# A graph network's spline layers: 3 of every 32 source-row tiles selected by one-hot products on TensorE

### Which function is being tuned?

```python
def _sconv(x, src, dst, basis, wi, W, R, b):
    z = jnp.einsum('nc,kco->nko', x, W)          # 64 taps of 32 x 32
    msg = 0
    for s in range(8):
        msg = msg + basis[:, s, None] * z[src, wi[:, s]]
    agg = segment_sum(msg, dst) / clip(cnt, 1)
    return agg + x @ R + b

x = _bn(_leaky(_sconv(x, src, dst, ...)) + x, g, be)   # three times, the last without leaky
```

### What does the change do?

In every step of a spline layer on the narrow path, the last tile of quarters 1, 2 and 3 is no longer gathered. Its edges' source numbers are split into a window (number / 16) and a slot (number mod 16). VectorE compares the windows with the partition numbers (`row_hot`), TensorE multiplies the 7 blocks of that by the 7 blocks of `xw` into one PSUM bank, which brings 16 rows per edge, and VectorE masks the right slot and adds the 16 (`picked`). The windows come by one DMA per step, broadcast to all partitions. The tap products of the step before move from all eight chunks to chunks 4 to 7, twice as many after each. The diff, cut to its core:

```diff
+PICKS = (1, 2, 3)
+PICK = 7
...
@@ SyncE
+            def load_picks(n1, i):
+                if path.picks:
+                    if due(n1):
+                        sp.wait_ge(row_hot_ready, PK * n1)
+                    sp.dma_start(row_of[:].rearrange("p k e -> p (k e)"), pick_rows[ds(i, 1), :]
+                                 .to_broadcast([P, PK * P])).then_inc(row_loaded, 16)
...
@@ GpSimd, gather_sources
                     for r in range(QUART):
                         s = QUART * q + r
+                        if q in skip and r == PICK:
+                            continue
                         gather(xg[:, s, :], table, idx[:, s:s + 1]).then_inc(x_in[q], 16)
...
@@ VectorE, l1_step
+                if path.picks:
+                    if due(n1):
+                        dve.wait_ge(pick_out, PK * n1)
+                    v.tensor_tensor(col_hot[:], ids_ps.unsqueeze(1).to_broadcast([P, PK, J]),
+                                    pick_col[:, ds(i, 1), :].rearrange("p o k -> p (o k)").unsqueeze(2)
+                                    .to_broadcast([P, PK, J]), ALU.is_equal).then_inc(col_hot_ready, 1)
+                    dve.wait_ge(row_loaded, 16 * (n1 + 1))
                 for ch in range(8):
                     its = slice(4 * ch, 4 * ch + 4)
+                    if ch % 2 == 0 and ch // 2 < len(path.picks):
+                        k = ch // 2
+                        v.tensor_tensor(row_hot[:, k], row_of[:, k, :].unsqueeze(1).to_broadcast([P, WB, P]),
+                                        rows_ps.unsqueeze(2).to_broadcast([P, WB, P]), ALU.is_equal
+                                        ).then_inc(row_hot_ready, 1)
...
-                    dve.wait_ge(x_in[ch // 2], 16 * QUART * (n + 1))
+                    dve.wait_ge(x_in[ch // 2], arrived1(path, ch // 2, n1 + 1))
+                    if ch % 2 and ch // 2 in path.picks:
+                        k = path.picks.index(ch // 2)
+                        dve.wait_ge(pick_done, PK * n1 + k + 1)
...
+                        v.tensor_tensor(picked[:], ps[:, 6, :].rearrange("p (j c) -> p j c", c=CH),
+                                        col_hot[:, k, :].unsqueeze(2).to_broadcast([P, J, CH]), ALU.mult
+                                        ).then_inc(pick_out, 1)
+                        dve.wait_ge(pick_out, PK * n1 + k + 1)
+                        v.tensor_reduce(xg[:, QUART * (ch // 2) + PICK, :], picked[:].rearrange("p j c -> p c j"),
+                                        AX.X, ALU.add).then_inc(pick_sum, 1)
+                        dve.wait_ge(pick_sum, PK * n1 + k + 1)
...
@@ TensorE
+            def pick_rows_of(l, i, k):
+                n1 = l * STEPS + i
+                pe.wait_ge(row_hot_ready, PK * n1 + k + 1)
+                if due(PK * n1 + k):
+                    pe.wait_ge(pick_out, PK * n1 + k)
...
+                for b in range(WB):
+                    tr = nc.tensor.matmul(ps[:, 6, :], row_hot[:, k, b, :], xw[:, b, :], start=(b == 0), stop=(b == WB - 1))
+                tr.then_inc(pick_done, 1)
...
-                for k in (2 * part8, 2 * part8 + 1):
+                for k in range(4 * part4, 4 * part4 + 4):
...
                 for ch in range(8):
                     item_sums(l, i, ch)
-                    if with_taps:
-                        tap_products(l, i - 1, 1 - par, ch)
+                    if ch % 2 == 0 and ch // 2 < len(path.picks):
+                        pick_rows_of(l, i, ch // 2)
+                    if with_taps and ch >= 4:
+                        tap_products(l, i - 1, 1 - par, ch - 4)
```

More of the change, by code:

```diff
@@ L44 @@
 BANK = 512
-Path = namedtuple("Path", "narrow items steps blocks")
+Path = namedtuple("Path", "narrow items steps blocks picks")
 def sizes(nodes, edges):
@@ L56, in path @@
         steps = -(-items // STEP)
-        return Path(narrow, items, steps, -(-steps * STEP // P))
+        return Path(narrow, items, steps, -(-steps * STEP // P), PICKS if narrow else ())
     return tiles, -(-windows // P), path(True, tiles + 1), path(False, tiles + windows)
@@ L87, in graph_kernel @@
     x_rows = dram("x_rows", [WB * P * J, CH], F32)
+    pick_rows = dram("pick_rows", [NARROW.steps, len(PICKS) * P], F32)
     ctx = ExitStack()
@@ L117, in graph_kernel @@
         w_taps = sb("w_taps", [P, LAYERS, TAPS // 4, CH])
+        PK = len(PICKS)
+        assert NARROW.steps <= P
+        pick_col = sb("pick_col", [P, NARROW.steps, PK])
+        pick_row = sb("pick_row", [P, PK * P])
+        row_of = sb("row_of", [P, PK, P])
+        row_hot = sb("row_hot", [P, PK, WB, P])
+        col_hot = sb("col_hot", [P, PK, J])
+        picked = sb("picked", [P, J, CH])
         tile_of = sb("tile_of", [P, NB])
@@ L223, in graph_kernel @@
         ids_ps = ps[:, 4, 15 * STEP:15 * STEP + J]
+        rows_ps = ps[:, 4, 15 * STEP + J:15 * STEP + J + WB]
         near = ps[:, 5, 0:12 * STEP]
@@ L258, in graph_kernel @@
         sum_ready, sum_done, root_in, root_out = sem("sum_ready"), sem("sum_done"), sem("root_in"), sem("root_out")
+        pick_in, pick_ready, pick_stored = sem("pick_in"), sem("pick_ready"), sem("pick_stored")
+        row_loaded, row_hot_ready, col_hot_ready = sem("row_loaded"), sem("row_hot_ready"), sem("col_hot_ready")
+        pick_done, pick_out, pick_sum = sem("pick_done"), sem("pick_out"), sem("pick_sum")
         x_ready, x_stored, out_ready, out_stored = (sem("x_ready"), sem("x_stored"), sem("out_ready"),
@@ L270, in rows0, with arrived0, arrived1 @@
             return 2 * 16 * path.steps
+        def arrived0(n):
+            return 16 * QUART * n
+        def arrived1(path, q, n1):
+            return arrived0(path.steps) + 16 * (QUART - (q in path.picks)) * n1
         def pairs_end(path):
@@ L291, in sync_program @@
                 sp.dma_start(win_before[0:path.blocks].bitcast(I32), a["first_before"]).then_inc(tables_in, 16)
+                sp.dma_start(pick_row[0:STEPS, :].bitcast(I32), a["pick_src"]).then_inc(pick_in, 16)
+                sp.dma_start(pick_col[:].bitcast(I32), a["pick_src_t"]).then_inc(pick_in, 16)
             else:
@@ L328, in sync_program, with load_indices @@
             rad_table = a["rad"] if path.narrow else rad_items
-            def load_indices(n, i):
+            def load_indices(i, before):
                 for half in range(2):
                     for q in (2 * half, 2 * half + 1):
-                        if due(n):
-                            sp.wait_ge(x_in[q], 16 * QUART * n)
+                        if due(before(q)):
+                            sp.wait_ge(x_in[q], before(q))
                     sp.sem_inc(loads_go, 1)
@@ L392, in sync_program @@
             load_radials(0, 0)
-            load_indices(0, 0)
+            load_indices(0, lambda q: 0)
             load_radials(0, 1)
@@ L399, in sync_program @@
                 store_runs()
+                sp.wait_ge(pick_ready, 2)
+                sp.dma_start(pick_rows[0:STEPS, :], pick_row[0:STEPS, :]).then_inc(pick_stored, 16)
+                sp.wait_ge(pick_stored, 16)
             with sp.Fori(1, STEPS) as i:
                 load_radials(i, 0)
-                load_indices(i, i)
+                load_indices(i, lambda q: arrived0(i))
                 load_radials(i, 1)
@@ L421, in sync_program @@
                     load_meta(base + i, i, coord_table, 0, 3)
-                    load_indices(base + i, i)
+                    load_indices(i, lambda q: arrived1(path, q, l * STEPS + i))
+                    load_picks(l * STEPS + i, i)
                 with sp.Fori(2, STEPS) as i:
                     load_meta(base + i, i, coord_table, 0, 3)
-                    load_indices(base + i, i)
+                    load_indices(i, lambda q: arrived1(path, q, l * STEPS + i))
+                    load_picks(l * STEPS + i, i)
                     load_carry(base + i - 2, i - 2)
@@ L472, in pool_program, with gather_sources @@
                     gather_block(b)
-            def gather_sources(table, n, group_free):
+            def gather_sources(table, n, group_free, skip=()):
                 for q in range(4):
@@ L511, in pool_program @@
                 gather_sources(x_rows, (l + 1) * STEPS,
-                               lambda q: pool.wait_ge(xm_ready[2 * q + 1], l * STEPS) if l else None)
+                               lambda q: pool.wait_ge(xm_ready[2 * q + 1], l * STEPS) if l else None, path.picks)
                 with pool.Fori(1, STEPS) as i:
                     gather_sources(x_rows, (l + 1) * STEPS + i,
-                                   lambda q: pool.wait_ge(xm_ready[2 * q + 1], l * STEPS + i))
+                                   lambda q: pool.wait_ge(xm_ready[2 * q + 1], l * STEPS + i), path.picks)
                 pool.wait_ge(rows_stored, rows0(path) + 16 * STEPS * (l + 1))
@@ L698, in narrow_tables @@
                 v.nop().then_inc(tables_ready, 1)
+                dve.wait_ge(pick_in, 32)
+                rows, cols = pick_row[0:STEPS, :], pick_col[:]
```

(45 more changed lines are left out.)

### What does the profiler show before the change?

One profiled execution on the slowest core, in us unless ns is written; L12 is line 12 of the kernel. 1 busy time (PEld: TensorE's weight loads), 2 busy tenths in 40 slices (PEclk: granted clock), 3 DMA queues, 4 the chain that ended last, 5 costly groups with the idle time before them and its releaser, 6 DMA issues.

```text
span 16285.7 us, 236296 instructions
## 1 busy us (share of the span) xinstructions
PE 11732.7 (72%) x80878; PEld 7299.9 (45%) x80878; DVE 9213.2 (57%) x16814; ACT 3692.8 (23%) x6319; POOL 12049.0 (74%) x12688
## 2 busy tenths in 40 slices
PE   6999999999566666666666666666666666666665
PEld 3555555555344444444434444444444444444443
DVE  7888888888444444444454444444444444444445
ACT  1222222222122222222212222222222222222221
POOL 5777777777677777777767777777767777777775
PEclk9888888888777777777877777777777777777787
DMA  2111111111111111111111111111111111111111
GB/s 47 23 23 23 23 23 23 23 23 22 36 18 18 18 18 18 18 18 18 17 28 18 18 18 18 18 18 18 18 23 21 18 18 18 18 18 18 18 18 25
DMA packets 824995, 336.51 MB, mean 21 GB/s; under 512 B 513307, under 2 KB 815336, under 8 KB 824552
## 3 DMA queue, kind: packets, MB, share of 16 engines
q0 software_dynamic: 408128, 224.68, 8.5%
q1 hardware_dynamic: 346248, 78.93, 2.3%
q10 hardware_dynamic: 70560, 32.14, 0.7%
HBM read 292.09 MB, written 42.68 MB: 21 GB/s over the span
## 4 chain that ended last, share of the span: by engine, by line
POOL 64%; issue 23%; PE 6%; DVE 4%; DMA 1%; POOLq 0%; DVEq 0%; ACT 0%; SPq 0%; ACTq 0%
POOL xg L452 64%; PE ps L1216 3%; PE ps L1233 1%; DVE big L885 1%; PE ps L1205 1%; PE ps L1197 1%; DMA xg<-in_x,idx 0%; POOL big L452 0%; DVE big L882 0%; DVE big L702 0%; DVE big L846 0%; DVE R L799 0%; DVE big L851 0%; DVE big L854 0%; POOLq L479 0%
## 5 line engine op out<-in xcount | busy, mean ns | idle before, releaser
L452 POOL DMA_INDIRECT xg<-x_rows,idx x9408 | 8878.6, 944 | 2959.6 <-issue 2866.6
L1314 PE MATMUL ps<-big 128*128 128x256 f32 x18816 | 5654.1, 452 | 1392.7 <-DVE big L1028 1263.2
L1314 PEld LDWEIGHTS ps<-big 128*128 128x128 f32 x18816 | 3996.4, 223 | 2879.8 <-issue 2292.7
L1028 DVE TENSOR_TENSOR big<-ps,xg 128x512 f32<-128x512 f32 x2352 | 1613.9, 686 | 5893.6 <-DMA xg<-x_rows,idx 5893.6
L638 ACT COPY big<-ps 128x512 f32<-128x512 f32 x4704 | 2760.9, 587 | 8773.6 <-PE ps L1314 8773.6
L1327 PE MATMUL ps<-big,w_taps 128*32 128x128 f32 x37632 | 2490.9, 394 | 2572.2 <-DVEq L1036 2572.2
L452 POOL DMA_INDIRECT xg<-in_x,idx x3136 | 3025.8, 965 | 1044.1 <-issue 965.1
L1022 DVE TENSOR_TENSOR big<-ps,onehot 128x1024 f32<-128x1024 f32 x2352 | 2862.0, 1217 | 106.0 <-DVE last L803 68.0
L1327 PEld LDWEIGHTS ps<-big,w_taps 128*32 128x32 f32 x37632 | 1109.8, 123 | 3770.4 <-DVEq L1036 2767.8
L1216 PE MATMUL ps<-w,big 65*128 65x256 f32 x6272 | 1901.7, 434 | 137.9 <-DVE big L885 137.3
L1216 PEld LDWEIGHTS ps<-w,big 65*128 65x128 f32 x6272 | 1250.6, 215 | 902.2 <-issue 531.7
(11 more groups left out here) (110 smaller groups left out, 3426.3 us busy)
## 6 DMA issues: line engine op xcount, KB each, us to landing
xg<-x_rows,idx POOLq DMA_INDIRECT x9408, 2.3
xg<-in_x,idx POOLq DMA_INDIRECT x3136, 2.3
agg_rows<-rts ACTq DMA_DIRECT2D x392, 64.0 KB
meta<-in_coord_t SPq DMA_DIRECT2D x294, 48.0 KB
big<-in_rad SPq DMA_DIRECT2D x196, 64.0 KB
idx<-in_src_t SPq DMA_DIRECT2D x784, 8.0 KB
meta<-meta_items SPq DMA_DIRECT2D x392, 32.0 KB
meta<-in_sh_t SPq DMA_DIRECT2D x98, 64.0 KB
```

What stands on the lines that cost most here:

```text
L452: return nc.gpsimd.indirect_dma_start(out=dst_tile, out_offset=None, in_=table, in_offset=bass.IndirectOffsetOnAxis(ap=index, axis=0))
L1028: v.tensor_tensor(xm[:, ring], hat[:, its, 0, :].unsqueeze(3).to_broadcast([P, 4, GROUP, CH]), xg[:, its, :].unsqueeze(2).to_broadcast([P, ...
L1314: tr = nc.tensor.matmul(ps[:, bank, 256 * h:256 * h + 256], xm[:, r].rearrange("p a c -> p (a c)"), bm[:, r].rearrange("p s k -> p (s k)") ...
```

### How long did it take before?

| what | value |
|---|---|
| median of 3 runs | 16306.3 us |
| the profiled execution | 16287.67 us, span 16285.7 us |
| PE busy | 11732.7 us, 72% |
| DVE busy | 9213.2 us, 57% |
| POOL busy | 12049.0 us, 74% |
| chain that ended last | POOL 64%, issue 23%, PE 6%, DVE 4% |
| stretch 4200 to 8000 us (first spline layer) | PE 2562.24, DVE 1836.26, POOL 2872.44 us busy of 3800, granted clock 0.79 |

### What was expected?

TensorE was to replace Pool as the bound of spline steps: about 24 us of old work, 19 to 20 us of picks and new waits, 44.2 against 40.0 us, times 294: +1250 us, 17550 us; range 17200 to 18150 us.

### Faster or slower?

Run time stayed within half a per cent, up by 0.19%.

| | before | after |
|---|---|---|
| median (27 runs each) | 16308.53 us | 16342.51 us |
| ratio, 95% interval | | 1.0019 [1.0013, 1.0025] |
| span of the profiled execution | 16285.7 us | 16330.2 us |

What follows compares the result with a forecast made beforehand.

Steps and rivals of the forecast that it cites:

- Pool set the pace before: Spline layers before the change: 32 indirect gathers 1.25 us apart make a step of 40.0 us.
- the change hands it to TensorE: Spline step: TensorE needs 43 to 44 us and becomes the bound, past Pool's old 40.0 and new 36.2 us.
- VectorE stays below the bound: Spline step: three comparisons, multiplications and reductions add some 8 us to VectorE's about 19 us.
- TensorE would hardly idle and its clock stay up: Spline layers: the clock stays up because TensorE hardly idles; falling in waits, it could cost several microseconds a step.
- the size of TensorE's step: Spline step after the change: 44.2 us against 40.0 us, times 294 steps, +1250 us.
- 8 chunks of item sums: TensorE in a spline step: eight groups of item sums at 1.93 us each.
- tap products: TensorE in a spline step: eight groups of tap products at 0.98 us each.
- transpose: TensorE in a spline step: transpose of the totals, raising 23.3 us to about 24 us.
- 3 picks: TensorE in a spline step: 3 x 7 added float32 products at 0.91 to 0.96 us, 19 to 20 us.
- new waits: Spline step: few new waits expected, half a microsecond to one a step.
- The rival that was named: Pick products back to back at 0.47 us: TensorE 34 us, Pool bound at 36.2 us, about 15200 us; faster: 0.06.

### Why the bound was right and the time was not

**The main cause.** The change makes the kernel 0.19% slower (1.0019 [1.0013, 1.0025]) because the bound of a spline step passes from Pool's gathers, 32 x 1.248 = 39.95 us, to TensorE, whose work grew to 40.13 us with the 3 x 7 block products in it, though Pool needs only 36.2 us now. Two runs show both halves. With one block product per pick instead of seven, every hand-over kept (the picks then bring rows of the first 2048 nodes alone), the kernel took 15190.6 us (0.9325 of before), which is the whole worth of three gathers. With the seven products kept and all 32 tiles gathered again it took 16337.4 us (1.0029 of before), as with 29. The gain of 1100 us was there, and TensorE's column work took it.

**What was right.** That Pool set the pace before; that the change hands it to TensorE; that VectorE stays below the bound (27.6 us of work in a step, 27 forecast); that TensorE would hardly idle and its clock stay up (granted clock 1.00 in the spline layers, 0.79 before). The direction came out right as well, but by luck more than by the sum: it hangs on 0.18 us a step (40.13 against 39.95), where 4.2 were forecast, and the same products with the taps in two groups instead of four are faster than before (0.9924).

**The step that failed is the size of TensorE's step**, put at 44.2 us and measured at 40.13. The mechanism held; each term of the sum was too dear:

| term, us a step | forecast | measured | how |
|---|---|---|---|
| 8 chunks of item sums | 15.4 | 14.4 | 1.93 x 8; measured 1.73 + 2 x 3.45 + 3 x 1.93 |
| tap products | 7.8 | 7.4 | 0.98 x 8; measured 4 x 1.86 |
| transpose | 0.7 | 0.16 | 24 less 23.3 |
| 3 picks | 19 to 20 | 18.1 | 21 x 0.91 to 0.96; measured 2 x 6.01 + 6.11 |
| new waits | 0.5 to 1 | 0 | |
| sum | 44.2 | 40.13 | |

**Why each was too dear.** The prices of the kernel before came from products that alternate with others: item sums between tap products, a dense product between products of 65 rows. A start-to-start time in such a sequence holds the turn as well as the product. In the new order two chunks of sums follow each other and take 3.45 us, 1.73 each and not 1.93; a pick of 14 instructions takes 6.01 us, 0.43 us each, where the dense product's 0.96 us made 0.48. It is the neighbours that count and not the length of the run: with one block product per pick, standing alone between item sums, the product took 0.86 us from its start to the next start, and 0.95 where tap products followed. What in the 65-row neighbours of the dense product costs it the 0.10 us was not tried. Regrouping alone shows the turn's price: with the tap products in two groups and not four, the same arithmetic took 39.55 us a step instead of 40.13, some 0.29 us for a round there and back, and the kernel took 16167.6 us (0.9924 of before). The Trainium skill's page "TensorEngine Tiling (Array Packing)", section Key Properties, says that a change of tiling mode drains the engine; the tap products are tiled by columns of 32 and the others not, and the trace agrees with a cost at these turns (0.29 us a round), but no run tells a drain from another cause. The 0.10 us beside the 65-row products, which are not tiled by columns, shows that such a cost arises elsewhere too. The Trainium skill's page "FP8 and Floating Point Precision", section TensorE Precision Notes, gives true float32 four passes through the array. An estimate from that page, 512 columns x 4 at 2.4 GHz, is 0.85 us a product and 6.0 us a pick, and the trace agrees (6.01).

**The move of the tap products had no term of its own.** Against the kernel before that is right: there the move alone gives 1.0002 [0.9992, 1.0012]. But the forecast took the price of eight small groups although the diff has four large ones; there lie 0.4 us of the taps' term and part of the sums' (three chunks stand between taps, not eight). And of what the move keeps away it saw the smaller part only, that the late groups cover VectorE's step start. With the picks in and the taps back in eight parts the kernel took 18543.5 us (1.1381): a wait of 0.7 us at the step's start appears, but the larger one is of 3.51 us a step, for VectorE's scan, which comes behind the first pick's multiplication and reduction, and after it the granted clock stays at 0.50 for 5.7 us.

**Why a small error of size became a large one of time.** TensorE's own step was off by 4.1 of 44.2 us, 9%. The forecast of the time is the difference of two nearly equal bounds, 44.2 - 40.0 = 4.2 us, so the same 4.1 us are nearly all of it: 4.1 x 294 steps = 1200 us, and 17550 - 1200 is the measured time within 15 us. (4.2 x 294 is 1235 us; the forecast had 1250.) The range, 17200 to 18150 us, was set around the sum with waits added on the high side, and did not ask what would follow if every price came out a little lower.

**The rival that was named**, products at half the price and 15200 us, was not what happened either. The products of a pick do run back to back, but at 0.86 us each and not at 0.47.

### What carries over to other kernels?

When work moves from the bounding engine to one with spare time, compute both engines' steps and ask how much the second can take: here two picks fit (40.13 less one pick of 6.0, so 34.1 us of TensorE work under Pool's 37.5) and gave 15560.3 us, 0.955 of before, while the third, at 6.0 us of TensorE for 1.25 us of Pool, gave all of it back. Price a product from a row where its neighbours are of the kind that it will have, and the turns between kinds separately; where the forecast is a difference of two near bounds, an error of some per cent in either is the whole answer. Look, too, at where in the order an engine waits for another: with the same arithmetic, the order of the tap products was worth 2200 us (behind all eight chunks or the last four), and their grouping some 170 us more (four groups instead of two).

### What was not expected?

- A turn between full 128x128 products and column-tiled ones and back costs TensorE some 0.29 us (39.55 against 40.13 us for two rounds fewer).
- At half clock the tap products hardly slow down: 16 instructions of 128 columns took 1.01 us in two stretches at 0.50, and 0.98 at 1.00, while item sums of 256 columns went from 1.92 to 3.71 us.
- VectorE's reduction of 128x512 to 128x32 took 1090 ns in the picks, reading SBUF with a stride of 32 elements, and 689 ns in the edge layer, reading PSUM with a stride of 8. In the other runs its mean lay between 1032 and 1127 ns. What makes the difference was not tried; VectorE was not the bound, and in the changed kernel it costs nothing.
- TensorE's share of busy time understates its spare time when the clock is low: before the change it was busy 67% in the spline layers, but at a mean granted clock of 0.79, and its work at full clock was 24 of 39.95 us, 60%.
